# One 2 KB-row load for a group's attention values, read as matmul weights at a stride of 16 words, and a single buffer of reciprocals

## The chip, the cores and the metric

The kernel runs on one core of a Trainium2 chip. The metric is the device time of one execution in microseconds (us); the median of several runs is compared.

## The reference, cut to what matters

```python
x = x + attention(layernorm(x), ctx, ctx, klen)     # q from x, k and v both from ctx
x = x + ffn(layernorm(x), ...)                      # top-1 of 64 experts per token

def attention(q, k, v, k_length):       # (8, 256, 512): 8 batches, 8 heads of 32 rows, 512 positions
    s = SCALE * log(k_length)
    attn = softmax(s * einsum('bhdq,bhdk->bhqk', qh, kh), axis=-1)
    return einsum('bhqk,bhdk->bhdq', attn, vh)
```

The feed-forward half normalises each of the 2048 rows again, picks one expert of 64 by sign signatures, applies its sign weights up and down with a ReLU between, scales, and adds the row back. The change doesn't touch it.

## The kernel before

The work is in two stages. The attention stage handles 64 heads in 16 groups of four; a group is 128 rows (partitions) of `x` and of `ctx`, and is worked in two pairs of heads, `p` = 0 and 1 (so 32 pairs in all). All engines run the same software pipeline over groups with orders of their own, written out by hand and held together by semaphores; every engine works strictly in its own program order.

For a pair, TensorE (PE) computes the scores with queries as rows (`scores_q`, L541) and VectorE (DVE) takes their row maxima (`reduce_scores`, L773, eight a pair); the maxima go back through PE (`max_rows`, L561) and ScalarE (ACT; `copy_rows`, L650, once a pair) as extra rows of the operands; then PE computes the scores with keys as rows (`scores_k`, L575), ACT takes their exponential (`exps`, L658, four a pair), and PE multiplies by the values (`values`, L590, two blocks of four matmuls a pair). The stationary operand of L590 is 64 columns of float32: 32 columns of values and 32 columns of ones, so that PE delivers the softmax's denominators beside the weighted sums. Each float32 matmul stands in the trace as two MATMUL and two LDWEIGHTS rows.

`vt`, the buffer of these weights, holds for each of two group buffers, four chunks of keys and two head pairs 96 words: values, ones, values. `load_v` (L494) fills it with two DMAs a group, each 128 rows of 8 pieces of 32 words (128 bytes).

The denominators make a round trip. ACT evacuates the sums (L671); SyncE (SP) collects the denominators to a dense tile by DMA (`collect_den`, L363, one transfer per pair, and two moves of numerators, L366); DVE inverts them (`invert`, L401, which stands in DVE's order right before `sum_signs`, L795, and the next pair's `reduce_scores`); SP writes the inverses to DRAM (L374, two DMAs), waits for them to land, and reads them back spread over partitions into `rden` (L377, two buffers); GpSimd (POOL) multiplies (L426) and adds the residual (L429), which raises `x2_done`.

SP's order sets the order of the transfers. All of these are issued on one queue:

```python
load_in(g + 3, 1 - par)                # L472 x2
load_res(g, par)                       # L500, first waits x2_done of group g - 2
load_v(g + 1, 1 - par)                 # L494 x2
collect_den(sp, g - 1, 1 - par, 1)     # L363, then L366 x2
spread_inverses(sp, g - 1, 1 - par)    # waits for L401; L374 x2; waits for landing; L377
put_y(sp, g - 2)                       # L384
collect_den(sp, g, par, 0)             # L363
load_stacks(g + 2, par)                # L482 x3, L486 x3
```

ACT's queue loads 512 KB blocks of feed-forward weights meanwhile. The second stage, routing and experts, starts when the last groups leave attention, at about 400 us of the span.

## Time and profile before

| | |
|---|---|
| median of 3 runs | 627.69 us (623.01 to 630.64) |
| the profiled execution | 624.07 us |
| its span in the profile | 622.2 us |
| mean granted TensorE clock in it | 0.911 of full speed |
| attention, first `values` block to last | 39.3 to 397.9 us of the span |

The profiled execution's own time is 1.9 us above its span. Times in the rows are counted from the start of the span. An idle time in square brackets is what the engine spent just before the row's instruction, and the arrow names what ended it. Busy time of an engine that is waited for by nobody costs nothing, so shares of the whole span are read last.

### The profile page before, as it was taken

Reading aid. Unit: us, or ns where it says so; the run is one execution under the profiler, and the core shown is the slowest. Engines: PE = TensorE matmul, PEld = TensorE weight load, DVE = VectorE, ACT = ScalarE, POOL = GpSimd, SP = SyncE. Lnnn points to the kernel's source line nnn. Section 1 sums busy time; section 2 is a strip of 40 time slices with the busy share of each in tenths; the row PEclk is TensorE's granted clock in tenths of the full one; section 3 lists DMA queues with packets and bytes.
Section 4 is the critical chain, followed back from the end, with each engine's and each line's share of the span. In section 5 each row is a group of like instructions: output and inputs, shape, how many; then the busy total and the mean of one; then the engine's idle time right before and its main releaser. Section 6 shows DMA issues by size and latency. Waiting matters only on the chain. (4 is left out here: it accounts for less than half of the span.)

```text
span 622.2 us, 11122 instructions
## 1 busy us (share of the span) xinstructions
PE 462.7 (74%) x2311; PEld 192.1 (31%) x2328; DVE 426.1 (68%) x964; ACT 329.8 (53%) x469; POOL 260.8 (42%) x448
## 2 busy tenths in 40 slices
PE   0398788887788787787788788498458777777781
PEld 0022222222222222222222222188234444444450
DVE  4557597777878778868778777238737576776772
ACT  0067576585586576676586587523024454444440
POOL 8202234444434434543434442424134555556542
PEclk9999798898988899989888899969757899989997
DMA  3944797697797797697697685354033444433221
GB/s 142 160 127 124 189 230 185 190 220 173 196 224 159 201 230 183 192 221 176 190 223 173 168 202 156 107 175 128 0 87 102 136 134 135 133 113 91 73 57 29
DMA packets 87753, 95.39 MB, mean 153 GB/s; under 512 B 47436, under 2 KB 60044, under 8 KB 87728
## 3 DMA queue, kind: packets, MB, share of 16 engines
q1 hardware_dynamic: 73392, 53.11, 37.5%
q10 hardware_dynamic: 9216, 33.56, 18.2%
q0 software_dynamic: 5120, 8.44, 4.5%
q8 instruction: 9, 0.15, 0.1%
q14 instruction: 16, 0.13, 0.1%
HBM read 75.79 MB, written 12.88 MB: 143 GB/s over the span
## 5 line engine op out<-in xcount | busy, mean ns | idle before, releaser
L773 DVE TENSOR_REDUCE mx<-sq_ps 128x1 f32<-128x512 f32 x256 | 163.9, 682 | 56.2 <-PE sq_ps L541 54.6
L658 ACT ACTIVATE arena<-st_ps,expscale 128x1024 f32<-128x1024 f32 x128 | 139.3, 1111 | 12.3 <-PE st_ps L575 11.3
L590 PE MATMUL pv_ps<-arena 128*64 128x512 f32 x512 | 138.0, 664 | 1.6 <-ACT arena L658 1.0
L541 PE MATMUL sq_ps<-arena 96*128 96x512 f16 x256 | 90.9, 414 | 44.7 <-DVE mx L773 24.6
L575 PE MATMUL st_ps<-arena 100*128 100x512 f16 x256 | 85.6, 419 | 19.4 <-ACT arena L650 17.9
L650 ACT ACTIVATE arena<-mt_ps 4x1024 f16<-4x1024 f32 x32 | 32.5, 1016 | 93.3 <-PE mt_ps L561 93.1
L1174 PE MATMUL sq_ps<-w_dn,arena 128*128 x240 | 76.1, 399 | 5.2 <-issue 2.4
L1162 PE MATMUL st_ps<-arena,w_up 128*128 128x64 f16 x512 | 49.4, 201 | 23.2 <-issue 22.6
L426 POOL TENSOR_TENSOR arena<-arena 128x512 f32<-128x512 f32 x16 | 20.3, 1270 | 101.3 <-DMA arena<-inv_d 101.3
L1162 PEld LDWEIGHTS st_ps<-arena,w_up 128*128 x512 | 40.9, 100 | 58.3 <-issue 34.9
L590 PEld LDWEIGHTS pv_ps<-arena 128*64 128x64 f32 x512 | 34.3, 151 | 73.6 <-issue 66.2
L541 PEld LDWEIGHTS sq_ps<-arena 96*128 96x128 f16 x256 | 20.2, 99 | 117.3 <-DVE mx L773 75.5
L1243 ACT ACTIVATE arena<-st_ps,wn 128x128 f16<-128x128 f32 x128 | 36.1, 365 | 29.0 <-PE st_ps L1153 28.7
L1512 POOL DMA_INDIRECT out<-arena x32 | 32.8, 1026 | 43.8 <-ACT arena L1261 22.6
L1252 ACT ACTIVATE arena<-arena 128x128 f16<-128x128 f32 x32 | 10.0, 311 | 74.5 <-DVE arena L1434 71.3
L1497 POOL DMA_INDIRECT arena<-ytab,arena x32 | 34.1, 1067 | 28.8 <-POOL arena L1494 26.5
L1419 DVE SCALAR_TENSOR_TENSOR arena<-st_ps,wn,arena 128x128 f16<-128x128 f32 x128 | 35.9, 343 | 13.0 <-ACT arena L1243 12.7
L677 ACT ACTIVATE w_dn<-arena 128x1024 f32 (+1 forms) x32 | 33.6, 1051 | 17.3 <-DMA arena<-in_dn_h 17.2
L795 DVE TENSOR_REDUCE sums_h<-w_up (+1 forms) x32 | 38.5, 1205 | 2.0 <-ACT w_up L677 1.7
L575 PEld LDWEIGHTS st_ps<-arena 100*128 100x128 f16 x256 | 21.1, 101 | 59.4 <-issue 28.4
L1429 DVE TENSOR_TENSOR arena<-st_ps,arena 128x256 f32<-128x256 f32 x32 | 13.6, 426 | 37.1 <-PE st_ps L1162 37.1
L677 ACT ACTIVATE w_up<-arena 128x1024 f32 (+1 forms) x32 | 33.7, 1053 | 0.2 <-DMA arena<-in_up_h 0.2
(150 smaller groups left out, 595.2 us busy)
## 6 DMA issues: line engine op xcount, KB each, us to landing
arena<-in_up_h ACTq DMA_DIRECT2D x32, 512.0 KB, 3.8
arena<-in_dn_h ACTq DMA_DIRECT2D x32, 512.0 KB, 5.6
arena<-arena SPq DMA_DIRECT2D x96, 128.0 KB, 5.2
arena<-in_x SPq DMA_DIRECT2D x32, 256.0 KB, 6.2
arena<-sctab SPq DMA_DIRECT2D x128, 64.0 KB
ytab<-arena SPq DMA_DIRECT2D x16, 258.0 KB, 7.5
arena<-in_ctx_k SPq DMA_DIRECT2D x16, 256.0 KB, 8.6
arena<-in_ctx_v SPq DMA_DIRECT2D x32, 128.0 KB, 5.9
```

The source lines that it names most:

```text
L541: pe.matmul(sq_ps[:, t, :], qst[0:96, pr.par, pr.p, e, q:q + P], kst[0:96, pr.par, pr.p, e, :], start=True, stop=True).then_inc(sq_done, 1)
L575: mm = pe.matmul(st_ps[:, 2 * e + c, :], kst[0:100, pr.par, pr.p, e, k:k + P], qst[0:100, pr.par, pr.p, e, :], start=True, stop=True)
L590: mm = pe.matmul(pv_ps[64 * e:64 * e + 64, :], vt[:, pr.par, 2 * half + c, e, HD * pr.p:HD * pr.p + 2 * HD], pt[:, 2 * half + e, c, :], st ...
L658: act.activation(pt[:, 2 * half + e], st_ps[:, 2 * e:2 * e + 2, :], ACT.Exp, scale=expscale[:, bass.ds(GH * pr.g + pr.j(e), 1)]).then_inc( ...
L677: act.activation(dst[:, bass.ds(pr.n * CH, CH)], stage[:, s], ACT.Sign)\
L773: dve.tensor_reduce(mx[:, pr.slot, e, c:c + 1], sq_ps[:, t, :], AX.X, ALU.max, negate=True).then_inc(max_done, 1)
L795: dve.tensor_reduce(sums_h[:, bass.ds(8 * k, 8)], src[:, bass.ds(k * CH, CH)].rearrange("p (e h) -> p e h", h=HID), AX.X, ALU.add).then_in ...
L1162: mm = pe.matmul(h_ps[tile.par][:, b], w, xhl[:, tile.par, :, c, cols], start=(c == 0), stop=(c == KC - 1))
L1174: mm = pe.matmul(banks[tile.par], hz[:, tile.par, k, b * P:(b + 1) * P], w, start=(b == 0 and k == 0), stop=(b == TB - 1 and k == 1))
L1243: ins = act.activation(xhl[:, par, 0, c], st_ps[:, par, c * P:(c + 1) * P], ACT.Copy, scale=wn[:, c:c + 1])
L1419: ins = dve.scalar_tensor_tensor(xhl[:, par, 1, c], st_ps[:, par, c * P:(c + 1) * P], wn[:, c:c + 1], xhl[:, par, 0, c], ALU.mult, ALU.sub ...
L1497: pool.indirect_dma_start(rows[:, k], None, ytab.rearrange("g p n -> (g p) n"), bass.IndirectOffsetOnAxis(ap=gidx[:, k:k + 1], axis=0), bo ...
```

## The change

The host lays the values of a group out as 128 rows of 512 words: for each of the 32 dimensions, four chunks of keys by four heads. One DMA of 128 rows of 2 KB loads them. `vt` becomes five slots of 512 words: ones, values, ones, values, ones. A matmul's 64 weight columns are 32 words of a slot of values and 32 of the neighbouring slot of ones, each 16 words (64 bytes) from the last. GpSimd's first fill of ones covers three slots instead of 512 words. `rden` loses its second buffer, and SP waits for `ratio_done`, the last multiply with it, ahead of L377.

```diff
-ARENA = 19480
+ARENA = 19496
...
+VROW = HD * KC * GH
...
-        vt = carve(0, 2 * KC * 2 * 3 * HD).rearrange("p (g c k n) -> p g c k n", g=2, c=KC, k=2)
+        vt = carve(0, 5 * VROW).rearrange("p (s n) -> p s n", s=5)
...
-        rden = carve(0, 2 * L).rearrange("p (s q) -> p s q", s=2)
+        rden = carve(0, L)
...
             wait(sp, inv_out, 32 * g + 32)
-            sp.dma_start(rden[:, par, :], bass.AP(inv_d.tensor, 0, [[L, GH], [0, HD], [1, L]]))\
+            wait(sp, ratio_done, g)
+            sp.dma_start(rden, bass.AP(inv_d.tensor, 0, [[L, GH], [0, HD], [1, L]]))\
                 .then_inc(rden_in, 16)
...
-            pool.tensor_tensor(att[:, par], att[:, par], rden[:, par], ALU.mult).then_inc(ratio_done, 1)
+            pool.tensor_tensor(att[:, par], att[:, par], rden, ALU.mult).then_inc(ratio_done, 1)
...
                 wait(sp, pv_done, 4 * (g - 1))
-                for p in range(2):
-                    sp.dma_start(
-                        vt[:, par, :, :, p * 2 * HD:(p * 2 + 1) * HD].rearrange("p c k n -> p (c k) n"),
-                        ctx_v[bass.ds(g, 1), p].rearrange("a p c n -> (a p) c n")).then_inc(v_in[par], 16)
+                sp.dma_start(vt[:, 1 + 2 * par],
+                             ctx_v[bass.ds(g, 1)].rearrange("a p n -> (a p) n")).then_inc(v_in[par], 16)
...
+            def values_and_ones(pr, e, c):
+
+                rows = vt[:, 1 + 2 * pr.par - pr.p:3 + 2 * pr.par - pr.p].rearrange(
+                    "p s (d m) -> p (s d) m", d=HD)
+                return rows[:, :, GH * c + pr.j(e)]
+
             def values(pr, half):
...
-                    wait(pe, v_in[pr.par], 32 * pr.turn + 32)
+                    wait(pe, v_in[pr.par], 16 * pr.turn + 16)
...
-                        mm = pe.matmul(pv_ps[64 * e:64 * e + 64, :],
-                                       vt[:, pr.par, 2 * half + c, e, HD * pr.p:HD * pr.p + 2 * HD],
+                        mm = pe.matmul(pv_ps[64 * e:64 * e + 64, :], values_and_ones(pr, e, 2 * half + c),
                                        pt[:, 2 * half + e, c, :],
...
-            pool.memset(vt[:, :, :, :, HD:2 * HD], 1.0).then_inc(setup_pool, 1)
+            pool.memset(vt[:, 0:5:2], 1.0).then_inc(setup_pool, 1)
...
-        "ctx_v": ctx.reshape(GROUPS, 2, 2, HD, KC, P).transpose(0, 2, 5, 4, 1, 3).reshape(
-            GROUPS, 2, P, KC * 2, HD),
+        "ctx_v": ctx.reshape(GROUPS, GH, HD, KC, P).transpose(0, 4, 2, 3, 1).reshape(
+            GROUPS, P, HD * KC * GH),
```

## Rows read from the trace of the kernel before

**Rows 1.** The page, busy shares of the span and granted clock in 40 slices.

```profile
PE 462.7 (74%) x2311; PEld 192.1 (31%) x2328; DVE 426.1 (68%) x964; ACT 329.8 (53%) x469; POOL 260.8 (42%) x448
PEclk9999798898988899989888899969757899989997
```

**Rows 2.** Timeline of ACT, `copy_rows` alone: start us, us, instruction.

```profile
79.17 1.02 ACT L650 ACTIVATE arena<-mt_ps 4x1024 f16<-4x1024 f32 x1 [2.12 <-PE mt_ps L561]
...
88.91 1.02 ACT L650 ACTIVATE arena<-mt_ps 4x1024 f16<-4x1024 f32 x1 [1.86 <-PE mt_ps L561]
...
99.71 1.02 ACT L650 ACTIVATE arena<-mt_ps 4x1024 f16<-4x1024 f32 x1 [2.71 <-PE mt_ps L561]
...
357.67 1.02 ACT L650 ACTIVATE arena<-mt_ps 4x1024 f16<-4x1024 f32 x1 [3.06 <-PE mt_ps L561]
```

**Rows 3.** Timeline of SP's queue, from one L500 to the next.

```profile
294.16 0.36 SPq L500 DMA_DIRECT2D arena<-in_x  x1
294.78 3.08 SPq L494 DMA_DIRECT2D arena<-in_ctx_v  x2
298.07 2.91 SPq L363 DMA_DIRECT2D arena<-arena  x1
...
306.63 0.60 SPq L377 DMA_DIRECT2D arena<-inv_d  x1
...
317.19 0.35 SPq L500 DMA_DIRECT2D arena<-in_x  x1
```

**Rows 4.** Timeline of POOL in the same stretch.

```profile
314.55 1.27 POOL L426 TENSOR_TENSOR arena<-arena 128x512 f32<-128x512 f32 x1 [6.96 <-DMA arena<-inv_d]
```

**Rows 5.** Timeline of DVE around the inversion of that group.

```profile
300.54 1.29 DVE L773 TENSOR_REDUCE mx<-sq_ps 128x1 f32<-128x512 f32 x2
303.81 0.25 DVE L401 RECIPROCAL arena<-arena 128x16 f32<-128x16 f32 x1 [1.98 <-DMA arena<-arena]
...
305.20 1.28 DVE L773 TENSOR_REDUCE mx<-sq_ps 128x1 f32<-128x512 f32 x2
```

**Rows 6.** Waits: engine and line, what for: us in total, times, longest.

```profile
DVE arena L401 <- DMA arena<-arena: 22.7, 14, 2.7
```

**Rows 7.** Instructions of L363: ns min/median/max of the issue, first and last start.

```profile
L363 SPq DMA_DIRECT2D arena<-arena x32: 524/589/4078, 49.1 to 399.5; - x32
```

**Rows 8.** Timeline of SP's queue, the one group without a load of values ahead.

```profile
384.40 0.34 SPq L500 DMA_DIRECT2D arena<-in_x  x1
384.85 0.52 SPq L363 DMA_DIRECT2D arena<-arena  x1
```

**Rows 9.** Timeline of DVE in that group.

```profile
387.14 0.25 DVE L401 RECIPROCAL arena<-arena 128x16 f32<-128x16 f32 x1 [0.27 <-DMA arena<-arena]
```

**Rows 10.** L500's transfers, 128 rows of 2 KB: from issue to landing.

```profile
DMA to landing us min/median/max: 2.5/6.8/7.9
```

**Rows 11.** One stretch: busy us by engine, granted clock, DMA share, GB/s.

```profile
287.00:302.00 15.00, 12.06 (x48) 3.85 (x46) 11.37 (x21) 11.55 (x12) 5.69 (x12) 0.91 0.99 231
```

**Rows 12.** Timeline of PE's matmuls around the inversion.

```profile
302.14 2.17 PE L590 MATMUL pv_ps<-arena 128*64 128x512 f32 x8
304.24 0.61 PE L541 MATMUL sq_ps<-arena 96*128 96x512 f16 x2
...
307.29 1.94 PE L590 MATMUL pv_ps<-arena 128*64 128x512 f32 x8
```

**Rows 13.** Timeline of weight loads, the last pair of the last of these blocks.

```profile
308.20 0.14 PEld L590 LDWEIGHTS pv_ps<-arena 128*64 128x64 f32 x2 [0.28 <-issue]
```

**Rows 14.** Weight loads by line: ns min/median/max.

```profile
L590 PEld LDWEIGHTS pv_ps<-arena x512: 132/137/232, 39.3 to 397.4; 128*64 128x64 f32 x171
```

**Rows 15.** The same for L1081, contiguous float32 weights.

```profile
L1081 PEld LDWEIGHTS sq_ps<-arena x64: 187/192/337, 406.2 to 431.8; 128*128 128x128 f32 x64
```

**Rows 16.** Timeline of POOL at the start of the span.

```profile
0.82 0.53 POOL L901 MEMSET arena<- 128x512 f32 x1
...
9.12 0.25 POOL L917 TENSOR_SCALAR sml<-mv 128x1 f32<-128x1 f32 x1 [0.57 <-POOL arena L907]
```

## Prediction

> **What bounds the kernel now.** I read the page first, and in it the shares only to see that no engine is full: PE has 74% of the span, DVE 68%, and the granted clock dips again and again in the attention part, so PE is often idle there [rows 1]. An engine that works strictly in order and is not full is being made to wait, so the second view is the period. ACT starts `copy_rows` once a pair; from the group that starts at 79.17 to the one at 357.67 lie 12 groups, 278.5 us, or 23.2 us a group [rows 2]. The best pairs show what the three compute engines can do: 9.7 us for a first pair (79.17 to 88.91) and 10.8 us for a second one (88.91 to 99.71), together 20.5 us [rows 2]. So about 2.7 us a group are lost to something beside their work.
>
> The third view is SP's queue. From one L500 to the next it takes 23.03 us (294.16 to 317.19), the group's period, and each step waits for the one before [rows 3]: L500 could go because POOL finished the residual; then two loads of values take 3.08 us to issue, then L363 takes 2.91 us to issue; the denominators land, and DVE starts the inversion at 303.81, 9.65 us after L500 [rows 3, 5]; L377 goes at 306.63, 2.82 us later, after the inverses were written and had landed [rows 3, 5]; the spread inverses let POOL start at 314.55, 7.92 us after that [rows 3, 4]; and the next L500 follows 2.64 us later, after two POOL operations [rows 3, 4]. 9.65 + 2.82 + 7.92 + 2.64 = 23.03: a closed loop. It touches the compute engines in one place, L401: DVE was free at 301.83 and stood still until 303.81 [rows 5], and such waits come to 22.7 us in 14 groups, 1.6 us each [rows 6]. Behind L401 on DVE stand the sum of signs and then the row maxima that PE and ACT need.
>
> **The load of values: two transfers of 128-byte pieces become one of 2 KB rows.** SP's issue falls from 3.08 us to what L500 takes for the very same shape, 0.36 us [rows 3]: 2.7 us off the loop. L363 behind it takes 2.91 us here [rows 3], while its median over all 32 is 0.589 [rows 7], and in the one late group where nothing but L500 stands ahead of it, 0.52 [rows 8]. I read the rest, 2.4 us, as SP being held up by the pieces still queued. So L363 is issued some 5 us sooner. That isn't what the loop gains, since its transfer still has to queue behind what was issued before. In the late group, with little else moving, DVE inverts 2.74 us after L500 (384.40 to 387.14) [rows 8, 9]; in a full group the 16 DMA engines are 0.99 busy for the 15 us around [rows 11], and L500's own rows take 6.8 us to land at the median and 7.9 at most [rows 10]. A transfer issued 1.3 us behind L500 on the same queue lands behind it: I take L500's slow 7.2 to 7.9 us, nearer the maximum since we are in the burst, plus 0.5 us, say 8.15 us instead of 9.65. The loop becomes 23.03 - 1.5 = 21.5 us. Bounds: nothing is saved if the engines' queue alone sets the landing; and the loop shrinks by 9.65 - 2.74 = 6.9 us if it doesn't at all, but then the compute engines' 20.5 us take over, so that the most is 2.7 us a group.
>
> What does DVE gain? L401 would stand ready at about 302.3, so DVE waits 0.5 instead of 1.98 us. Its next need is PE: `scores_q` behind a block of values started at 304.24 [rows 12], and its first 128x512 matmul was there some 0.4 us later, at 304.65, while DVE came at 305.20 [rows 5, 12]. In this group only 0.55 us are to be had at once; the remainder of the stall was covered by PE, which ran at a lowered clock (that block took 2.17 us against 1.94 at full speed) [rows 12]. The idle time that lowers the clock comes from these same waits, so part of this comes back too. Ends: 0.55 and 2.7 us a group. I take 1.8, just above the loop's 1.5, because the loop is what paces the groups and a little of the clock comes back. Over the 13 periods that have both the load and the wait: 13 x 1.8 = 23.4 us (ends 7 and 35).
>
> **The weights read at a stride of 16 words.** A weight load of 64 contiguous float32 columns takes 137 ns [rows 14], one of 128 takes 192 [rows 15]: 0.86 ns a column on top of 82 ns. So only 55 ns of a load depend on how fast columns arrive. Inside a block a pair of loads lasts 0.14 us after 0.28 us of idle, once in 0.43 us [rows 13]: a load may triple before a matmul waits for it. Only the first load of a block stands on the path, 64 blocks in all. No row has PE weights at a stride above one word. Ends: no change, as 0.86 ns a column is a slow pace at which to fetch a new word each time (0 us); and every column eight times slower, 82 + 440 = 522 ns, which puts 0.38 us ahead of each block and 4 x 0.09 us inside it, 0.76 x 64 = 48 us. I take a doubling, 55 ns x 64 = 3.5 us, near the lower end, because the only measured rows are flat and most of their time doesn't scale with columns.
>
> The Trainium skill speaks against this edit: "SBUF — State Buffer", section "Door 1: The DMA port swizzle", says that SBUF is read in lines of 16 bytes, that accesses within a line run at full rate and that each step to a new line is penalised. Here each column is a new line, where four contiguous ones share one. [...] That rule is the last rival below.
>
> **The ones and the start.** POOL's fill goes from 512 to 1536 words a partition: 0.53 us becomes 1.6 [rows 16]. POOL was late already at its first normalisation, 0.57 us behind its fills [rows 16], and the first group's operands wait for POOL, so 1.1 us go straight to the end (0 to 1.1).
>
> **One buffer of reciprocals, and its wait.** SP waits for `ratio_done` ahead of L377. Behind it stand L384, L363 and the six stacks, so a real wait would be dear. But SP has passed L500 in the same turn, which waits for `x2_done` of the same group's residual, the operation right after that multiply: the new wait is met each time, 12 us earlier (294.16 against 306.63) [rows 3]. If that cover were gone it would cost up to POOL's 1.27 us [rows 4]. Zero, both ends.
>
> **Sum.** 624.07 - 23.4 + 3.5 + 1.1 = 605.3 us against the profiled execution. That execution is 3.6 us (0.6%) below the median of 627.69, inside the scatter of 623 to 631. Against the median the same sum gives 608.9; I say 608.
>
> **The rivals.**
> (a) The stall goes and another wait takes its place: PE at its lowered clock, or weights that ACT waits for. For it: only 0.55 us were free in the group shown [rows 5, 12]. Against it: pairs of 9.7 and 10.8 us exist in the same run [rows 2]. 627.7 - 7 + 4.6 = 625.
> (b) The change doesn't do what it says: the queue of the DMA engines, not the count of pieces, holds L363 and its landing. For it: 0.99 busy [rows 11]; the same bytes move. Against it: L363 needs 2.9 us to issue only behind L494 [rows 3, 7, 8]. 627.7 + 4.6 = 632.
> (c) Slower: the strided weights. From 0.3 us more per load (437 ns, about three times) a load outlasts the 0.43 us it may hide in, and its cost, 0.3 + 4 x 0.01 us over 64 blocks or 22 us, takes the whole gain. At eight times a column: 627.7 - 23.4 + 1.1 + 48 = 653. Nothing in the trace excludes it; for it stands only that each column fetches four times as far apart as any column PE reads now.
> (d) More: both pairs reach their best times, 2.7 us a group, and weights cost nothing: 627.7 - 35 + 1 = 594.
>
> **How the numbers follow.** Forecast 0.52 (598 to 618, some tenth of the whole above 615), (a) 0.18, (b) 0.09, (c) 0.12, (d) 0.09. Two per cent, 12.6 us, is about what this kernel's measurement tells from no change. Faster than 615.1: 0.44 of the forecast's 0.52, and (d): 0.53, and a little of (a): 0.55. Slower than 640: (c), 0.12. Within: 0.33. The range leaves out (c) and the lower half of (d): 593 to 632, which takes in (a) and (b).
>
> **What the changed profile would show.** L494 once a group, at about 0.36 us; L363 behind it near 0.6; DVE's idle time ahead of L401 from 22.7 us to under 8; L500 to L500 about 21.4 us; 12 groups in some 257 us. L590's weight loads near 190 ns, blocks of values at 1.94 to 2.0 us. POOL's first fill at 1.6 us; no wait of SP for L426. I would be wrong if L363 still takes 2 us or more to issue, if L401's waits vanish while the period stays at 23, or if the weight loads pass 0.4 us.

## The result, and the profile after

The changed kernel takes 623.01 us at the median of 20 runs, against 629.14 us for 20 runs of the kernel before: a ratio of 0.9845 with a 95% interval of 0.9809 to 0.9881. Taken again later, on 12 runs against 17, it was 623.89 against 628.48, 0.9924 (0.9889 to 0.9959). The ratios, here and below, are of the fast runs alone, those within 1.5% of the fastest run of their kernel, and the medians are of all runs, so the ratios are not those of the medians. So the change gains about one per cent, 4 to 10 us. The forecast was 608 us, some 20 us of gain: the sign was right and the size was more than twice too large. The profiled execution after took 621.51 us with a span of 619.7 us, against 624.07 and 622.2 us.

What answers to [rows 1]: the shares of the engines hardly moved, and only PE's weight loads grew, from 192 to 204 us.

```profile
PE 459.4 (74%) x2311; PEld 204.1 (33%) x2328; DVE 424.3 (68%) x964; ACT 330.5 (53%) x469; POOL 262.4 (42%) x448
PEclk9999788889898999898999999869658999999996
```

The period next, as in [rows 2]: ACT's timeline, `copy_rows` (now L655) of the same two groups, start and length in us.

```profile
79.88 1.02 ACT L655 ACTIVATE arena<-mt_ps 4x1024 f16<-4x1024 f32 x1 [2.12 <-PE mt_ps L561]
...
354.47 1.02 ACT L655 ACTIVATE arena<-mt_ps 4x1024 f16<-4x1024 f32 x1 [2.88 <-PE mt_ps L561]
```

Twelve groups take 274.6 us, 22.88 us a group; before it was 278.5 us, 23.21 a group. The forecast had 257. The 0.33 us a group are what all of the change's work came to, in these two executions, in the stage that it changes.

Now SP's queue of the group shown in [rows 3], from one load of residual rows (L500) to the next.

```profile
293.94 0.35 SPq L500 DMA_DIRECT2D arena<-in_x  x1
294.56 0.33 SPq L495 DMA_DIRECT2D arena<-in_ctx_v  x1
295.10 0.60 SPq L364 DMA_DIRECT2D arena<-arena  x1
295.76 1.26 SPq L367 DMA_DIRECT2D arena<-arena  x2
303.03 1.16 SPq L375 DMA_DIRECT2D inv_d<-arena  x2
306.40 0.60 SPq L379 DMA_DIRECT2D arena<-inv_d  x1
307.19 0.37 SPq L386 DMA_DIRECT2D ytab<-arena  x1
307.69 0.59 SPq L364 DMA_DIRECT2D arena<-arena  x1
308.70 1.93 SPq L484 DMA_DIRECT2D arena<-arena  x3
310.68 1.98 SPq L488 DMA_DIRECT2D arena<-arena  x3
...
316.34 0.34 SPq L500 DMA_DIRECT2D arena<-in_x  x1
```

SP's part went as the diff promises. The load of values is one issue of 0.33 us where two took 3.08 us, the collection behind it takes 0.60 us where it took 2.91, and it is out at 295.70, 1.8 us after L500, where before it was out 6.8 us after it [rows 3]. But the read of the inverses, L379, goes 12.46 us after L500 (293.94 to 306.40), where before it went 12.47 us after it [rows 3]. In this group all of SP's five microseconds turned into waiting. DVE and POOL of the same group, answering to [rows 5] and [rows 4]:

```profile
300.83 1.28 DVE L778 TENSOR_REDUCE mx<-sq_ps 128x1 f32<-128x512 f32 x2
302.75 0.25 DVE L403 RECIPROCAL arena<-arena 128x16 f32<-128x16 f32 x1 [0.64 <-DMA arena<-arena]
```

```profile
313.71 1.27 POOL L428 TENSOR_TENSOR arena<-arena 128x512 f32<-128x512 f32 x1 [5.08 <-DMA arena<-inv_d]
```

The inversion comes 8.81 us after L500 instead of 9.65, the read 3.65 us after the inversion instead of 2.82, and POOL's multiply 7.31 us after the read instead of 7.92. Over groups 3 to 13 the means of the four legs (from these three timelines) are 9.71, 2.96, 7.99 and 2.70 us before (a period of 23.37), and 9.16, 3.60, 7.32 and 2.70 us after (22.77). The first leg gained 0.55 us, the second gave back 0.64, and the third gained 0.67.

The waits, SP's first (answering to no group of before; there L377's wait for the inverses in DRAM was 26.4 us in 16 times), then the engines' ([rows 6] for L403).

```profile
SPq L375 <- DVE arena L403: 84.8, 15, 8.1
SPq L379 <- DMA inv_d<-arena: 36.2, 16, 3.4
SPq L500 <- POOL arena L431: 35.5, 14, 7.3
```

```profile
POOL arena L428 <- DMA arena<-inv_d: 102.7, 16, 9.6
PE sq_ps L541 <- DMA arena<-arena: 25.0, 12, 8.8
ACT w_dn L682 <- DMA arena<-in_dn_h: 20.3, 12, 3.1
...
DVE arena L403 <- DMA arena<-arena: 11.0, 11, 2.1
```

DVE's stall at the inversion halved, from 22.7 us to 11.0. Two other waits for transfers are longer: PE's for the operand stacks grew from 17.5 to 25.0 us, ACT's for the weights from 17.2 to 20.3 us (22.3 and 18.4 in a second profile of the changed kernel). SP's wait for the inverses to land grew by 9.8 us.

The parts that were to cost something, answering to [rows 7], [rows 14] and [rows 16]: the issues of the collections, the weight loads and matmuls of the values, and POOL's start.

```profile
L364 SPq DMA_DIRECT2D arena<-arena x32: 527/586/647, 49.8 to 396.9; - x32
```

```profile
L596 PEld LDWEIGHTS pv_ps<-arena x512: 184/200/231, 40.4 to 394.5; 128*64 128x64 f32 x171
L596 PE MATMUL pv_ps<-arena x512: 592/592/1134, 40.4 to 394.9; 128*64 128x512 f32 x171
```

```profile
0.82 1.39 POOL L906 MEMSET arena<- 128x1536 f32 x1
...
9.97 0.25 POOL L922 TENSOR_SCALAR sml<-mv 128x1 f32<-128x1 f32 x1 [0.57 <-POOL arena L912]
```

A collection never takes more than 0.647 us to issue (4.078 before). A strided weight load takes 200 ns, 63 more than a contiguous one; the median block of values, from its first matmul to its last's end, went from 1.937 to 2.005 us, 0.07 us on each of 64 blocks. The fill takes 0.86 us longer, and the first `copy_rows` of the span starts at 32.8 instead of 31.7 us.

### The profile page after: what moved, and what is told of

It is laid out like the page before. It is cut to its first block and busy times, and to the rows that moved or that the text cites. A ratio compares the mean times of both kernels' runs of the same rounds, so it can differ in the third digit from the quotient of the medians.

```text
span 619.7 us, 11101 instructions
## 1 busy us (share of the span) xinstructions
PE 459.4 (74%) x2311; PEld 204.1 (33%) x2328; DVE 424.3 (68%) x964; ACT 330.5 (53%) x469; POOL 262.4 (42%) x448
## 5 line engine op out<-in xcount | busy, mean ns | idle before, releaser
L575 PE MATMUL st_ps<-arena 100*128 100x512 f16 x256 | 84.2, 413 | 16.4 <-ACT arena L655 15.2
L1179 PE MATMUL sq_ps<-w_dn,arena 128*128 x240 | 73.7, 388 | 5.4 <-DVE arena L1446 2.5
L655 ACT ACTIVATE arena<-mt_ps 4x1024 f16<-4x1024 f32 x32 | 32.5, 1017 | 79.3 <-PE mt_ps L561 79.1
L596 PEld LDWEIGHTS pv_ps<-arena 128*64 128x64 f32 x512 | 46.9, 203 | 64.7 <-issue 56.9
L428 POOL TENSOR_TENSOR arena<-arena 128x512 f32<-128x512 f32 x16 | 20.3, 1271 | 102.7 <-DMA arena<-inv_d 102.7
L541 PEld LDWEIGHTS sq_ps<-arena 96*128 96x128 f16 x256 | 20.3, 99 | 117.9 <-DVE mx L778 69.3
L1248 ACT ACTIVATE arena<-st_ps,wn 128x128 f16<-128x128 f32 x128 | 36.2, 365 | 27.6 <-PE st_ps L1158 27.3
L1517 POOL DMA_INDIRECT out<-arena x32 | 32.8, 1026 | 42.7 <-ACT arena L1266 25.1
L682 ACT ACTIVATE w_dn<-arena 128x1024 f32 (+1 forms) x32 | 33.7, 1052 | 20.3 <-DMA arena<-in_dn_h 20.3
L1424 DVE SCALAR_TENSOR_TENSOR arena<-st_ps,wn,arena 128x128 f16<-128x128 f32 x128 | 36.0, 344 | 12.4 <-ACT arena L1248 12.0
```

What stands on the lines that cost most here:

```text
L541: pe.matmul(sq_ps[:, t, :], qst[0:96, pr.par, pr.p, e, q:q + P], kst[0:96, pr.par, pr.p, e, :], start=True, stop=True).then_inc(sq_done, 1)
L575: mm = pe.matmul(st_ps[:, 2 * e + c, :], kst[0:100, pr.par, pr.p, e, k:k + P], qst[0:100, pr.par, pr.p, e, :], start=True, stop=True)
L596: mm = pe.matmul(pv_ps[64 * e:64 * e + 64, :], values_and_ones(pr, e, 2 * half + c), pt[:, 2 * half + e, c, :], start=(half == 0 and c == ...
L682: act.activation(dst[:, bass.ds(pr.n * CH, CH)], stage[:, s], ACT.Sign)\
L1179: mm = pe.matmul(banks[tile.par], hz[:, tile.par, k, b * P:(b + 1) * P], w, start=(b == 0 and k == 0), stop=(b == TB - 1 and k == 1))
L1248: ins = act.activation(xhl[:, par, 0, c], st_ps[:, par, c * P:(c + 1) * P], ACT.Copy, scale=wn[:, c:c + 1])
```

## The experiments

The theory after the result: what the load gives back to SP is not on the path, because the landing of everything in the burst (256 KB each of `x`, keys and values, and the collections) is set by the DMA engines, and because the real pacer is the read of the inverses, which is slow itself and holds the stacks and the write of `y` behind it. The rivals: the weights cost more than the trace shows (the gain is there and is eaten); the wait of the one buffer costs something; SP's issue is still what counts, only less of it. All kernels compute the whole reference. Ratios are to the kernel before, run beside each on the same chip; "legs" are, as above, L500 to inversion, inversion to read, read to multiply, multiply to the next L500.

### The change taken apart

**One transfer, but pieces of 128 bytes and contiguous weights.** Slots of 32 words of values and of ones alternate in `vt`, so the load is one issue of 16 pieces a row.

```diff
-        vt = carve(0, 5 * VROW).rearrange("p (s n) -> p s n", s=5)
+        vt = carve(0, 2 * (2 * PIECES + 1) * WIDE).rearrange("p (g s n) -> p g s n", g=2, n=WIDE)
...
-                sp.dma_start(vt[:, 1 + 2 * par],
-                             ctx_v[bass.ds(g, 1)].rearrange("a p n -> (a p) n")).then_inc(v_in[par], 16)
+                sp.dma_start(vt[:, par, 1:2 * PIECES:2],
+                             ctx_v[bass.ds(g, 1)].rearrange("a p s n -> (a p) s n")).then_inc(v_in[par], 16)
...
+                m = GH * c + pr.j(e)
+                q = 2 * (m // STEP) + 1 - pr.p
+                return vt[:, pr.par, q:q + 2].rearrange("p s (d m) -> p (s d) m", d=HD)[:, :, m % STEP]
...
```

with STEP = 1, PIECES = 16 / STEP and WIDE = 32 STEP words; the weights' stride is STEP words.

> The changed kernel with the words of a group in another order: the weights are contiguous again, and the one transfer consists of 16 pieces of 128 bytes a row. Theory (the strided read costs what a block of values lengthened by, and the count of pieces is what holds SP's queue): a weight load is back at 137 ns and a block at 1.94 us, 4 us in all; but the denominators' transfer again takes some 2.9 us to issue and lands 9.7 us after the residual's load, so the time is that of the kernel before plus about 1 us for the larger fill, ratio 1.00 to 1.005. Rival (it is the two transfers, not their pieces, that SP pays for): the denominators' transfer issues in 0.6 us and the time is 4 us under the changed kernel, ratio about 0.978.

Measured: 630.98 against 628.17 us, 1.0038 (0.9992 to 1.0083), no gain. SP's queue behind L500 (the columns as above):

```profile
298.94 0.36 SPq L501 DMA_DIRECT2D arena<-in_x  x1
299.55 0.57 SPq L496 DMA_DIRECT2D arena<-in_ctx_v  x1
300.33 5.18 SPq L365 DMA_DIRECT2D arena<-arena  x1
```

The issue of one load is short, and the collection behind it takes 5.18 us, not the 2.9 expected: the hold-up of SP moved from the second load to it. It goes by the number of pieces (2048 here and before), not by the number of transfers.

**The sizes between: pieces of 256 and 512 bytes.** The same kernel with STEP = 2 (8 pieces, weights at a stride of 2 words) and STEP = 4.

> The changed kernel with eight pieces of 256 bytes a row in one transfer, weights at a stride of 2 words. If what costs is each new line of 16 bytes, two columns now share a line and a weight load takes 137 to 165 ns, against 194 at a stride of 4 and 200 at 16; if any stride costs, it takes about 195. Theory on SP (pieces hold it): 1024 pieces lie between the 512 that held nothing and the 2048 that held 5 us, so the denominators' transfer issues in 0.6 to 2.5 us. Ratio 0.985 if it is near 0.6 and the weights are cheap, 1.00 if it is near 2.5.

> The changed kernel with four pieces of 512 bytes a row in one transfer, weights at a stride of 4 words (16 bytes). If each new line of 16 bytes costs the same however far away it lies, a weight load takes 200 ns as at a stride of 16; if the cost grows with the stride, 137 to 160 ns. If the count of pieces holds SP, 512 pieces are few enough that the denominators' transfer issues in 0.6 to 1 us, and the time is that of the changed kernel less what the weights win: ratio 0.978 (weights win) to 0.985 (they don't). If SP is held by bytes and not by pieces, nothing differs from the changed kernel but the weights.

Measured: 624.98 us, 0.9966 (0.992 to 1.0012), and 626.97 us, 0.9961 (0.9913 to 1.0009). Weight loads, of the two kernels in turn:

```profile
L597 PEld LDWEIGHTS pv_ps<-arena x512: 135/138/231, 40.1 to 400.3; 128*64 128x64 f32 x171
```

```profile
L597 PEld LDWEIGHTS pv_ps<-arena x512: 192/194/231, 40.2 to 399.4; 128*64 128x64 f32 x171
```

| piece, bytes | pieces of a load | stride of weights, words | weight load, ns | collection's issue behind the load, median us | ratio |
|---|---|---|---|---|---|
| 128 | 2048 | 1 | 137 | 5.04 | 1.0038 |
| 256 | 1024 | 2 | 138 | 1.58 | 0.9966 |
| 512 | 512 | 4 | 194 | 0.60 | 0.9961 |
| 2048 | 128 | 16 | 200 | 0.60 | 0.9845, 0.9924 |

SP's hold-up is gone at 512 bytes, and the time moves by less than a per cent, where 1.5 to 2.2 were expected. A weight load takes no longer at a stride of two words and nearly the longest time at four. The intervals at 256 and 512 bytes overlap that of the changed kernel's second measurement but not of its first, so which of these strides is best with the read of before isn't told.

**The load undone, the strided weights kept.** Two transfers of 8 pieces of 128 bytes fill the slot of 512 words.

```diff
-                sp.dma_start(vt[:, 1 + 2 * par],
-                             ctx_v[bass.ds(g, 1)].rearrange("a p n -> (a p) n")).then_inc(v_in[par], 16)
+                for t in range(2):
+                    sp.dma_start(
+                        vt[:, 1 + 2 * par].rearrange("p (a t n) -> p t a n", t=2, n=HD)[:, t],
+                        ctx_v[bass.ds(g, 1), t].rearrange("a p c n -> (a p) c n")).then_inc(v_in[par], 16)
...
```

> The changed kernel with the load undone alone: two transfers of 8 pieces of 128 bytes a row, weights still at a stride of 16 words. Theory: the load was the whole gain, the rest are costs, so this is the kernel before plus 4 us for the weights and 1 us for the fill: ratio 1.005 to 1.01; the denominators' transfer takes 2.9 us to issue, VectorE's waits for it come to about 22 us. Rival (the gain is the clock's and the order's, not the load's): ratio about 0.985, as the whole change.

Measured: 633.63 against 628.17 us, 1.0115 (1.003 to 1.0199): 2 to 12 us of cost for the weights, the fill and the single buffer together. The prediction's 3.5 + 1.1 us lie inside; the medians differ by 5.5 us. DVE's waits at the inversion are back at 26.3 us. The load itself is then worth the difference to the changed kernel, some 10 us by the medians (12 to 17 by the ratios), though the two were not run side by side.

**The one buffer alone**, in the kernel before:

```diff
...
-            sp.dma_start(rden[:, par, :], bass.AP(inv_d.tensor, 0, [[L, GH], [0, HD], [1, L]]))\
+            wait(sp, ratio_done, g)
+            sp.dma_start(rden, bass.AP(inv_d.tensor, 0, [[L, GH], [0, HD], [1, L]]))\
...
```

> The kernel before with one buffer of reciprocals and the wait for the last multiply with it, and nothing else. Theory: the wait is met each time, so there is no difference, ratio 0.997 to 1.003 and no wait of SP for the multiply. Rival (the single buffer couples SP to GpSimd): SP waits for the multiply ahead of the read of the inverses, ratio above 1.005.

Measured: 629.36 against 628.17 us, 1.0011 (0.9967 to 1.0054), and no wait of SP for the multiply in its list. No cost shows.

### Is the stall at the inversion the loss?

**The collection ahead of the burst.** `collect_den(sp, g - 1, 1 - par, 1)` moves ahead of `load_res` and `load_v` in the changed kernel.

```diff
                     load_in(g + 3, 1 - par)
+                    collect_den(sp, g - 1, 1 - par, 1)
                     load_res(g, par)
                     load_v(g + 1, 1 - par)
-                    collect_den(sp, g - 1, 1 - par, 1)
```

> The changed kernel with the denominators of a group collected ahead of the loads of the residual and the values in SP's order. Theory (the gain went because the denominators still land behind what was issued before them): the transfer is issued some 2 us earlier and 512 KB less stand ahead of it, VectorE's waits for it fall from 11 us to under 3, the time from L500 to the inversion no longer matters, ratio to the kernel before 0.965 to 0.978. Rival (PE's waits for its stacked operands and its lowered clock pace the groups now): VectorE's waits vanish, PE's waits for stacks grow from 16 us to over 20, ratio 0.98 to 0.99.

Measured: 622.07 against 629.3 us, 0.9927 (0.9878 to 0.9976): no more than the changed kernel. DVE's wait at the inversion is gone from the list of waits (11.0 us in the changed kernel), so the prediction's whole stall was taken away, and the group still takes 22.27 us. The expected 0.965 to 0.978 is missed, and the rival's growth of PE's waits for the stacks too (23.4 us, 25.0 in the changed kernel). Part of the time is in the wait that follows:

```profile
SPq L375 <- DVE arena L403: 74.9, 15, 6.9
SPq L379 <- DMA inv_d<-arena: 43.0, 16, 3.1
```

SP now waits 43.0 us for the inverses to land in DRAM (36.2 in the changed kernel), behind the burst that was issued between. So the stall at the inversion was at most the smaller part of the loss: this profile has 0.6 us a group less than the changed kernel's, and four reads, below, take off 2.3. The 0.6 us don't show in the total, because what follows the first `copy_rows` of the fifteenth group takes 272.3 us here and 265.2 in the changed kernel. In the second profile of the changed kernel it takes 270.2, so that stretch differs by 5 us between executions of one kernel.

**The loads of the next `x` and keys behind the read.** `load_in(g + 3, 1 - par)` moves behind `spread_inverses`.

> The changed kernel with the loads of x and of keys for a later group (512 KB) moved in SP's order from ahead of the residual's load to behind the read of the inverses, where the DMA engines stand idle for some 4 us of each group. Theory (the burst of transfers in the first 15 us of a group is what makes everything land late): residual's load to inversion falls from 9.2 to under 8 us, ACT's waits for weight blocks from 20 us to under 12, ratio 0.96 to 0.975. Rival (the transfers are only shifted, the stacks now land behind them): PE's waits for stacks grow beyond 16 us and the ratio stays at 0.98 to 0.99.

Measured: 627.81 against 629.3 us, 1.001 (0.9959 to 1.0062). DVE's wait is 0.5 us in all, read to multiply falls from 7.32 to 5.95 us, L500 to inversion grows from 9.16 to 10.73, and the changed kernel's gain is gone. PE's waits for the stacks grow from 25.0 to 32.8 us, as the rival had it, though the ratio is above its range too.

### Is the read of the inverses the pacer?

**The read as four transfers.** In the changed kernel, one transfer over four heads (the slowest dimension of its pattern is 4) becomes one for each head, 32 partitions each.

```diff
-            sp.dma_start(rden, bass.AP(inv_d.tensor, 0, [[L, GH], [0, HD], [1, L]]))\
-                .then_inc(rden_in, 16)
+            for j in range(GH):
+                sp.dma_start(rden[HD * j:HD * j + HD], bass.AP(inv_d.tensor, j * L, [[0, HD], [1, L]]))\
+                    .then_inc(rden_in, 16)
...
-            wait(pool, rden_in, 16 * g + 16)
+            wait(pool, rden_in, 64 * g + 64)
```

> The changed kernel with the inverses read back by four transfers, one for each head's 32 partitions, instead of one over four heads. Theory (the single transfer runs on few of the 16 DMA engines, and what is issued behind it, the stacks, waits there): from that read to GpSimd's multiply 7.3 us become 5 to 6 in spite of three more issues of 0.6 us, the key stacks land sooner than 9 us, PE's waits for them fall from 16 us to under 6, ratio 0.965 to 0.978. Rival (its landing is set by the queue alone): three more issues add 1.8 us to the loop, ratio 0.99 to 1.00.

Measured: 598.45 against 629.3 us on 4 runs, 0.957 (0.9472 to 0.9667), more than expected; the kernels below repeat the effect. The span is 593.5 us. SP, POOL and ACT in the middle of the stage:

```profile
222.32 1.73 SPq L380 DMA_DIRECT2D arena<-inv_d  x4
...
231.37 0.54 SPq L501 DMA_DIRECT2D arena<-in_x  x1
```

```profile
225.66 1.26 POOL L429 TENSOR_TENSOR arena<-arena 128x512 f32<-128x512 f32 x1 [1.30 <-DMA arena<-inv_d]
```

```profile
225.08 1.02 ACT L656 ACTIVATE arena<-mt_ps 4x1024 f16<-4x1024 f32 x1 [2.98 <-PE mt_ps L562]
234.62 1.02 ACT L656 ACTIVATE arena<-mt_ps 4x1024 f16<-4x1024 f32 x1 [1.62 <-PE mt_ps L562]
245.52 1.02 ACT L656 ACTIVATE arena<-mt_ps 4x1024 f16<-4x1024 f32 x1 [2.75 <-PE mt_ps L562]
```

POOL starts 3.34 us after the issue of the read, not 7.31, and each of the four lands 2.0 us after its issue at the median. The pairs take 9.54 and 10.90 us: the best pairs of [rows 2], in nearly every group, 20.6 us a group. POOL's wait for the read fell from 102.7 to 32.4 us, and PE's for the stacks from 25.0 to 13.7; ACT's wait for the feed-forward weights, 20.3 us, is gone from the list. The mean granted clock from 63 to 363 us is 0.98, against 0.93 in the changed kernel and 0.91 before.

**The same in the kernel before**, two buffers kept.

> The kernel before (two loads of 128-byte pieces, contiguous weights, two buffers of reciprocals), with the inverses read back by four transfers of 32 partitions. Theory (the single read over four heads paced the groups in both kernels, by its own landing and by what waited behind it): SP's waits for GpSimd ahead of the residual's load all but vanish, the denominators' transfer still takes some 3 us to issue, but nobody waits long for it; ratio 0.95 to 0.965, at or below the changed kernel with the same four reads (0.957), since its weights cost 4 us less. Rival (the load of the change is worth its full price once the read no longer covers it): ratio 0.97 to 0.985.

Measured: 614.52 against 628.48 us, 0.9733 (0.9667 to 0.98). The rival held: with the faster read the change is worth 0.957 against 0.9733, about 1.6%. The two ran on different chips and their intervals touch at 0.9667; the next kernel ran beside this one, and the intervals are apart.

**Four reads and pieces of 256 bytes** (STEP = 2).

> One transfer of eight pieces of 256 bytes a row, weights at a stride of 2 words, and the inverses read back by four transfers. Theory (a weight load at a stride of 2 costs what a contiguous one costs, 4 us less than at 16, and 1024 pieces hold SP for about 1 us, which nobody waits for now): 4 us under the changed kernel with four reads, ratio 0.947 to 0.953. Rival (1024 pieces hold SP long enough to give it back, as they did with the single read): ratio 0.957 to 0.965.

Measured: 601.87 us, 0.9559 (0.9497 to 0.9621), between the two ranges, with weight loads of 138 ns. The collection behind the 1024 pieces issues in 0.58 us, where it took 1.58 with the single read. It and the kernel with four reads above are the best two versions run, and beat both kernels; their intervals overlap. With the collection ahead of the burst as well:

> The same, and the denominators collected ahead of the loads of the residual and the values. Theory (VectorE's waits for the denominators were 1.2 us in all with four reads, so there is nothing left to win): within 0.3% of the kernel without it. Rival (the pieces ahead of the denominators still delay the inversion): 0.5 to 1% less.

Measured: 606.62 us, 0.9657 (0.96 to 0.9714), no better; by the point estimates it is 1% slower, which neither side expected, and the intervals overlap.

**The read as two transfers over two heads each.** The same rows again, with two issues and a slowest dimension of 2: if the number of issues helps, it is faster than one; if the slowest dimension counts, slower.

```diff
-            sp.dma_start(rden, bass.AP(inv_d.tensor, 0, [[L, GH], [0, HD], [1, L]]))\
-                .then_inc(rden_in, 16)
+            for j in range(0, GH, 2):
+                sp.dma_start(rden[HD * j:HD * j + 2 * HD],
+                             bass.AP(inv_d.tensor, j * L, [[L, 2], [0, HD], [1, L]])).then_inc(rden_in, 16)
...
-            wait(pool, rden_in, 16 * g + 16)
+            wait(pool, rden_in, 32 * g + 32)
```

> The changed kernel with the inverses read back by two transfers, each over two heads and 64 partitions. Theory (a transfer runs on as many DMA engines as its slowest dimension allows, so 4 heads use four engines, two heads two engines, and 32 partitions of one head sixteen): both transfers use the same two engines, read to multiply grows from 7.3 to 10 us and more, ratio 1.01 to 1.05. Rival (what counts is that there are several transfers): read to multiply falls to about 5 us, ratio 0.965 to 0.98.

Measured: 664.65 against 628.24 us, 1.0575 (1.0507 to 1.0643).

```profile
POOL arena L429 <- DMA arena<-inv_d: 147.3, 16, 11.8
```

Slower than the theory's 1.05 at most. POOL starts 10.9 and 11.6 us after the issue in two groups (227.48 to 238.38, 252.62 to 264.20), the write of `y` behind it takes 10.8 us to land at the median (7.0 in the changed kernel, 2.9 with four reads), and a group takes 25.0 us. The slowest dimension counts, not the number of issues.

### Is it SP's loop or the queue?

**The load of residual rows behind the read**, in the changed kernel, which opens the loop: POOL's residual no longer releases the loads of values and the collection.

```diff
                     load_in(g + 3, 1 - par)
-                    load_res(g, par)
                     load_v(g + 1, 1 - par)
                     collect_den(sp, g - 1, 1 - par, 1)
                     spread_inverses(sp, g - 1, 1 - par)
+                    load_res(g, par)
                     put_y(sp, g - 2)
```

> The changed kernel with the load of the residual moved in SP's order from ahead of the values to behind the read of the inverses: SP no longer waits for GpSimd's sum ahead of the denominators, so the loop is open, while the read itself is as slow as before. Loop theory: the period falls to what the compute engines need, 20.6 us a group, ratio 0.95 to 0.965. Queue theory (the stacks and loads that lie behind the slow read on the same DMA engines pace the groups): read to multiply stays at 7 us and more, PE's waits for stacks stay at 16 us or grow, ratio 0.985 to 1.00.

Measured: 618.02 against 628.24 us, 0.9832 (0.9771 to 0.9894). No wait of SP for POOL's residual is left in its list (35.5 us in the changed kernel), and a group takes 22.54 us, 0.3 less than the changed kernel's. Read to multiply falls to 6.11 us, below the 7 that the queue theory had, but the loop theory's 20.6 us a group are far off, and the ratio is no better than the changed kernel's first, 0.9845 (0.9809 to 0.9881).

**The changed kernel again**, beside some of these.

> The changed kernel as it is, once more, beside the others. Ratio 0.980 to 0.990, as before; if it comes out at 0.995 with the kernel of four 512-byte pieces at 0.996, then the difference between these two is one of the runs and not of the kernels.

Measured: 623.89 against 628.48 us, 0.9924 (0.9889 to 0.9959), as given above, outside the expected 0.980 to 0.990. So the difference to the kernel of 512-byte pieces (0.9961) is not told from that of the runs.

**Both: four reads, and the residual rows behind them.**

> The changed kernel with four reads of the inverses and the residual's load behind them. Theory (with four reads SP's wait for GpSimd's sum is down to 3 us in all, the loop is open already): same as with four reads alone, ratio 0.95 to 0.965. Rival (256 KB less ahead of the denominators still counts): 0.94 to 0.95.

Measured: 625.39 against 628.24 us, 0.9895 (0.9848 to 0.9943). This was expected to be the best or near it, and loses most of what four reads gained. Its SP queue, and PE ten microseconds on:

```profile
214.99 0.36 SPq L501 DMA_DIRECT2D arena<-in_x  x1
215.54 0.37 SPq L387 DMA_DIRECT2D ytab<-arena  x1
216.03 0.56 SPq L364 DMA_DIRECT2D arena<-arena  x1
216.77 1.94 SPq L485 DMA_DIRECT2D arena<-arena  x3
```

```profile
227.87 0.60 PE L542 MATMUL sq_ps<-arena 96*128 96x512 f16 x2 [1.48 <-DMA arena<-arena]
```

The stacks are issued about where they are issued with four reads alone (at a first pair's `copy_rows`, give or take 0.4 us there and 1.8 here), but all six land 10.3 us after the first one's issue at the mean, 9.2 there. PE then waits 1.1 to 2.9 us for them in 7 of the groups 3 to 13, and these groups' second pairs take 11.4 to 15.1 us instead of some 11; the mean granted clock from 63 to 363 us is 0.92, not 0.98. POOL's read is as quick as with four reads alone (3.43 us from issue to multiply). So a quick read doesn't help by itself: the stacks behind it have to land early too. Why they land later here stays open. The 256 KB of residual rows now go ahead of them, but in eight of eleven groups the trace has the last packet of these rows and of the write of `y` before the first packet of the stacks.

## Why the prediction was wrong

**The view of the loop.** Right that SP's loop is closed, that its four legs add up to the period, and that compute engines could do 20.5 us a group: with four reads they do 20.6. Right too that a little of the clock comes back (0.91 to 0.93 from 63 to 363 us in the two profiles). Wrong that L401 is the one place where the loop touches them. PE's stacks and the write of `y` are queued behind the read of the inverses, and it is there that the groups lose most: the stall at the inversion was removed entirely with the collection ahead of the burst, and 22.27 us a group remained. The six stacks of a group land 12.4 us after the first one's issue in the changed kernel and 9.2 us with four reads (means of groups 4 to 14).

**The step that failed** is the landing, "say 8.15 us instead of 9.65", and with it "1.8, just above the loop's 1.5", the term of 23.4 us. L363's issue fell as forecast. Over groups 3 to 13 the denominators then landed 9.04 us after L500 at the mean, where before it was 9.69. L500's own rows took 7.71 us, as the prediction had it (7.2 to 7.9), but the collection landed 1.33 us behind them and not 0.5. The inversion came 0.55 us sooner (9.71 to 9.16), and the inverses' landing in DRAM, a leg that the prediction carried over as it was, gave 0.64 back. Its own sign of being wrong, L401's waits gone while the period stays at 23, came half true: the waits fell to 11.0 us and not under 8, and the period of these groups is 22.77 us.

The prediction took all 16 DMA engines to be full around the landing, from the 0.99 of [rows 11]. The mean hides the end of the stretch. In [rows 11]'s columns (busy us by engine and count, granted clock, DMA share, GB/s), first the changed kernel over the same stretch and in the last microsecond before its denominators land, at 302.7 us, then the kernel with four reads in the last microsecond before its own landing, at 237.9 us:

```profile
287.00:302.00 15.00, 13.39 (x54) 4.44 (x56) 11.48 (x21) 11.44 (x12) 5.18 (x10) 0.89 0.96 244
...
301.70:302.70 1.00, 1.00 (x6) 0.42 (x6) 0.41 (x1) 1.00 (x2) 0.45 (x2) 1.00 0.25 92
```

```profile
236.90:237.90 1.00, 1.00 (x6) 0.73 (x8) 1.00 (x2) 1.00 (x2) 0.51 (x3) 1.00 1.11 327
```

In ten of the groups 3 to 13 of the changed kernel the share falls to 0.17 to 0.29 for half a microsecond or more in the last 3 us before the landing; with four reads it never falls below 1.03 there. With four reads the collection lands 5.64 us after its issue at the mean, against 7.75. So what holds the denominators at the end is less the burst on all engines than what a few engines still have to do. The paragraph on the leg that was never questioned shows how the read of the inverses leaves a quarter of the engines behind the others, and the collection was sooner when that read alone was changed. Of the updates of a collection's semaphore in the trace two come at its landing, so it seems to run on two engines itself; no run changed that pattern, so how much of the delay is its own is open.

What the term was worth is told best by the kernel with the load undone: 633.63 us against 623.01 and 623.89, some 10 us, where 23.4 was put (23.65 us a group by `copy_rows` against 22.88). The costs, put at 4.6 us, come to 5.5 by the same medians. The L500 periods of groups 3 to 13 fell by 0.6 us, and by the legs that is read to multiply (7.99 to 7.32). The second profile of the changed kernel has 8.88, 3.53, 7.61 and 2.70 us, so the split among the legs isn't firm.

**Rival (b)**, the queue of the DMA engines, was the nearer one for the landing, and got 0.09, though what holds the landing is the queue of some engines and not of all. Its condition was put too strictly: it had L363's issue held up by the queue as well, which was false (0.60 us now), and so the whole of it was dismissed on the issue's evidence. **Rival (a)**, that another wait takes the stall's place, fits the lists of waits in kind: PE's for the stacks grew by 7.5 us, ACT's for weights by 3.1, about what DVE's lost (11.7). But the stacks are not among the waits that it named, and PE's clock, which is, rose. Its 625 us is nearest to what was measured, in part by luck: it puts 7 us of gain against 4.6 of costs, where about 10 and 5.5 were measured.

**The weights.** Right: 55 ns forecast, 63 measured (137 to 200), and 3.5 us forecast for blocks that grew by 0.068 us, 4.4 us in all 64. The price comes at once between strides of two and four words, and is nearly the same at four and sixteen, not in proportion to the stride. The Trainium skill's rule in "SBUF — State Buffer", section "Door 1: The DMA port swizzle", which the prediction weighed, is borne out: it wants two accesses in a 16-byte line for full rate, which a stride of two words of four bytes has (138 ns) and one of four has not (194 ns). The rule belongs to rival (c), not to the last rival as the prediction says. Rival (c) is excluded: a load stays at 231 ns at most, inside the 0.43 us that it may hide in.

**The fill and the single buffer.** Right: 1.1 us on the first `copy_rows`, nothing for the wait.

**The leg that was never questioned.** Read to multiply was the second longest of the four, and the prediction took its 7.92 us as given. The trace before had the evidence: POOL waits 101.3 us for it in 16 groups, the longest wait for a transfer in that list. In the changed kernel's windows just behind the read (the same columns), the DMA share is about a quarter, though a part of the 258 KB write of `y` still waits behind it:

```profile
309.00:309.50 0.50, 0.22 (x4) 0.20 (x4) 0.47 (x3) 0.00 (x0) 0.00 (x0) 1.00 0.24 57
309.50:310.00 0.50, 0.50 (x5) 0.11 (x2) 0.38 (x1) 0.29 (x1) 0.00 (x0) 1.00 0.28 86
```

A quarter of 16 engines is four, the slowest dimension of the read's pattern. The packets in the trace bear it out. In each of eleven groups (the third to the thirteenth), before and after alike, 96 of the 128 rows of `y`'s write move within 2.5 us of the read's issue, and the other 32, a quarter, not until 4.9 us or more after it. With 2 in that place 112 rows move early and 16, an eighth, wait for 8.8 us or more. And the read's semaphore gets four updates at the landing, each of the two transfers over two heads gets two, and each of the four transfers sixteen. With 2 the leg takes about 11 us, with 32 it takes 3.4. The rows count no engines by name, so that four of them carry the read is inferred from the share, from these counts and from the three sizes. The Trainium skill has this rule in "DMA: Bandwidth & Descriptors", section "Why a DMA increments its semaphore by 16 and not by 1": a transfer issued by SP runs on the largest number of engines up to 16 that divides the slowest dimension of both its patterns. The three runs agree with it.

## What to carry to other kernels

When SP's issue time falls, ask first whether the engines that a transfer needs were idle: a mean share of 0.96 over 15 us hid a last microsecond at 0.25, in which only a few engines still had work. Of a closed loop, price every leg, and begin with the one whose transfer leaves most of the DMA engines idle; here that was an unnoticed pattern whose slowest dimension is 4, and one edit of it (0.9733 in the kernel before, by itself) was worth more than the whole change. The wide load by contiguous rows paid for its strided weights with either read, by about 1% with the single read and 1.6% with four.

## What the runs showed of the hardware

- Splitting a replicated read of 128 x 512 float32 from DRAM over one slowest dimension of 4, into four transfers with a slowest dimension of 32, cut the time from its issue to its use from 7.3 to 3.4 us; two transfers with a slowest dimension of 2 made it about 11 us. Of a write of 128 rows issued just behind it, 32 rows waited for the single read, and 16 rows for the two transfers.
- With the single read, an issue on SP's queue behind a load of 2048 pieces of 128 bytes takes 5.0 us at the median, behind 1024 pieces of 256 bytes 1.6, behind 512 or 128 pieces 0.60. Whether the 2048 pieces are one transfer or two makes little difference to the sum of the load's and the next issue: 5.6 us in one, 5.7 us in two (kernel before). With four reads that sum is 3.8 us for the 2048 pieces in two, and the issue behind 1024 pieces takes 0.58 us, so the count of pieces doesn't set it alone.
- Weight loads of 64 float32 columns take 137, 138, 194 and 200 ns at strides of 1, 2, 4 and 16 words.
